# Softmax sums inside ScalarE's exponential, and layer-norm statistics moved across a block boundary, in a four-layer attention and feed-forward kernel

## The diff under test

In `attention2` VectorE's maximum is written negated, and ScalarE takes it as the bias of the exponential, which now runs tile by tile and sums its rows as it goes (`accum_out`). The probabilities stay unnormalised: TensorE transposes them after the exponential alone, and the inverse sums are applied in the residual add, which becomes one fused multiply-add for each tile. The statistics for `ffn2`'s layer norm (`vector_stats`) move from the start of `ffn2` to the end of `attention2`'s VectorE work. A root on one column is put ahead of ScalarE's last group of copies, and in `ffn2` the two roots of the layer norm come before the first weight copy. The normalised tiles of `ffn2` now lie in a buffer that held packed weights.

```diff
-def attention2(nc, sems, m, bank, given):
+def attention2(nc, sems, m, bank, given, following):
...
                 for half in range(HALVES):
-                    pe.wait_ge(s_p, half + 1)
+                    pe.wait_ge(s_exp, HT * (half + 1))
                     for j in range(HT):
                         mm = nc.tensor.transpose(bank[half][:, j * P:(j + 1) * P], p[:, half * HT + j, :], m.ident[:, :])
...
                 for half in range(HALVES):
-                    act.wait_ge(s_shift, half + 1)
-                    nc.scalar.activation(half_of(p, half), half_of(p, half), ACT.Exp).then_inc(s_exp, 1)
+                    act.wait_ge(s_top, half + 1)
+                    for j in range(half * HT, (half + 1) * HT):
+                        nc.scalar.activation(p[:, j, :], p[:, j, :], ACT.Exp, bias=top[:, j:j + 1],
+                                             accum_out=total[:, j:j + 1]).then_inc(s_exp, 1)
...
                 keep_weights(1)
+                nc.scalar.activation(root[:, :], m.eps[:, 0:1], ACT.Sqrt)
                 keep_weights(2)
...
-                    link(nc.vector.tensor_reduce(top[:, tiles], own, X, ALU.max))
-                    nc.vector.tensor_tensor(own, own, top[:, tiles].unsqueeze(2).broadcast_to([P, HT, P]), ALU.subtract).then_inc(s_shift, 1)
-
-                def normalised(half):
-                    own = half_of(p, half)
-                    tiles = slice(half * HT, (half + 1) * HT)
-                    dve.wait_ge(s_exp, half + 1)
-                    link(nc.vector.tensor_reduce(total[:, tiles], own, X, ALU.add))
-                    link(nc.vector.reciprocal(total[:, tiles], total[:, tiles]))
-                    link(nc.vector.tensor_tensor(total[:, tiles], total[:, tiles], valid[:, tiles], ALU.mult))
-                    nc.vector.tensor_tensor(own, own, total[:, tiles].unsqueeze(2).broadcast_to([P, HT, P]), ALU.mult).then_inc(s_p, 1)
+                    nc.vector.tensor_reduce(top[:, tiles], own, X, ALU.max, negate=True).then_inc(s_top, 1)
+
+                def inverse():
+                    dve.wait_ge(s_exp, NT)
+                    link(nc.vector.reciprocal(total[:, :], total[:, :]))
+                    link(nc.vector.tensor_tensor(total[:, :], total[:, :], valid[:, :], ALU.mult))
...
-                for half in range(HALVES):
-                    normalised(half)
+                inverse()
                 given.decode(dve, 1)
                 scaled(1, 0)
                 for i in range(NT // 2):
                     dve.wait_ge(s_o, i + 1)
-                    xs = m.x_all[:, 2 * i:2 * i + 2, :].rearrange("p j n -> p (j n)")
-                    nc.vector.tensor_tensor(xs, xs, bank[2 + i][:, :], ALU.add).then_inc(s_x, 1)
+                    for t in range(2 * i, 2 * i + 2):
+                        nc.vector.scalar_tensor_tensor(m.x_all[:, t, :], bank[2 + i][:, t % 2 * D:(t % 2 + 1) * D], total[:, t:t + 1],
+                                                       m.x_all[:, t, :], ALU.mult, ALU.add).then_inc(s_x, 1)
                 scaled(1, 1)
                 given.decode(dve, 2)
                 for half in range(2):
                     scaled(2, half)
+                dve.wait_ge(s_x, NT)
+                for half in range(HALVES):
+                    following[half].vector_stats(nc, dve, m.x_all[:, half * HT:(half + 1) * HT, :])
...
-def ffn2(nc, sems, m, bank, following):
+def ffn2(nc, sems, m, bank, norms, following):
...
-                weights_high(0)
                 for half in range(HALVES):
                     norms[half].scalar(nc, act, m.eps)
+                weights_high(0)
                 turned_high(0)
...
-                for half in range(HALVES):
-                    norms[half].vector_stats(nc, dve, m.x_all[:, half * HT:(half + 1) * HT, :])
                 norms[0].vector_rstd(nc, dve)
                 for j in range(HT):
                     norms[0].vector_xn(nc, m.x_all, j)
...
+            xn = m.packed[:, 1, :].bitcast(F32).rearrange("p (j n) -> p j n", n=D)
+            norms = [Norm(nc, until_ffn2, sems, f"f2_{half}", xn[:, half * HT:(half + 1) * HT, :]) for half in range(HALVES)]
+            attention2(nc, sems, m, bank, weights, norms)
+            ffn2(nc, sems, m, bank, norms, queries)
```

More of the change, by code:

```diff
@@ L1482, in attention2 @@
         valid = sb("a2_valid", [P, NT])
+        root = sb("a2_sqrt_warm", [P, 1])
         w = sb("w2_f32", [P, 2 * NI])
@@ L1489, in attention2 @@
         s_chain = sems("a2_chain")
-        s_shift = sems("a2_shifted")
+        s_top = sems("a2_top")
         s_exp = sems("a2_exp")
-        s_p = sems("a2_probs")
         s_pT = sems("a2_pT_psum")
@@ L1817, in split @@
             return Split(lambda part: sb(f"f2_{name}_{part}", shape, F32R))
-        norms = [Norm(nc, ctx, sems, f"f2_{half}") for half in range(HALVES)]
         xT = split("xT", [P, KD, T])
@@ L2619, in program @@
             queries = Attention3Input(nc, until_ffn2, later, m)
-            attention2(nc, sems, m, bank, weights)
-            ffn2(nc, sems, m, bank, queries)
+            xn = m.packed[:, 1, :].bitcast(F32).rearrange("p (j n) -> p j n", n=D)
+            norms = [Norm(nc, until_ffn2, sems, f"f2_{half}", xn[:, half * HT:(half + 1) * HT, :]) for half in range(HALVES)]
+            attention2(nc, sems, m, bank, weights, norms)
+            ffn2(nc, sems, m, bank, norms, queries)
             sems.close()
```

## The computation

```python
def _L2_xattn_ref(hidden_states, memory_tokens, memory_mask):
    B, S, D = hidden_states.shape
    scale = 1.0 / jnp.sqrt(jnp.asarray(D, hidden_states.dtype))
    scores = jnp.einsum('bsd,bmd->bsm', hidden_states, memory_tokens) * scale
    neg_inf = jnp.asarray(-1e+30, scores.dtype)
    scores = jnp.where(memory_mask[:, None, :], scores, neg_inf)
    attn = jax.nn.softmax(scores, axis=-1)
    readout = jnp.einsum('bsm,bmd->bsd', attn, memory_tokens)
    valid_b = jnp.any(memory_mask, axis=-1)
    out = jnp.where(valid_b[:, None, None], readout, jnp.zeros_like(readout))
    return out
...
    x = x + _L2_xattn_ref(_layernorm(x, axis=-1), ctx_2048, mask_BxS2_bk0)
    x = x + _L2_ffn_ref(_layernorm(x, axis=-1), L2_ffn_gate_W_packed, L2_ffn_gate_scales, ...)
```

## The kernel as it stood

| | before |
|---|---|
| median of 3 runs | 939.94 us (939.28 to 940.9) |
| the profiled execution, its own time | 940.08 us |
| its span in the profile | 938.3 us |
| mean granted TensorE clock | 0.818 |
| busy: PE / DVE / ACT / POOL | 745.0 / 730.0 / 524.7 / 207.1 us |

### Its profile

How to read it: one execution, slowest core, us unless ns; L and a number is a source line. 1 busy time by engine, 2 the same in 40 slices (tenths; PEclk the granted TensorE clock), 3 DMA queues, 4 the chain that set the end, 5 groups by cost and what they waited for, 6 DMA issues and landing times. The chain is left out here.

```text
span 938.3 us, 15915 instructions
## 1 busy us (share of the span) xinstructions
PE 745.0 (79%) x5931; PEld 495.3 (53%) x5935; DVE 730.0 (78%) x1312; ACT 524.7 (56%) x825; POOL 207.1 (22%) x286
## 2 busy tenths in 40 slices
PE   5966746777776647995659998996999969899997
PEld 4753412333332324774548886773333335788886
DVE  5997569999999985988968857877788644788776
ACT  1495348887787844862446655443655654334332
POOL 2800067766667640001000000003301100000000
PEclk9997955555555557996869999997999979999999
DMA  9368135655655620111000198300221011111101
GB/s 317 123 114 165 46 58 89 110 102 100 106 93 90 113 46 12 35 35 23 0 1 1 31 170 132 75 1 1 57 50 36 4 52 34 52 51 51 36 16 46
DMA packets 150077, 62.70 MB, mean 67 GB/s; under 512 B 118896, under 2 KB 145648, under 8 KB 150000
## 3 DMA queue, kind: packets, MB, share of 16 engines
q1 hardware_dynamic: 148784, 61.39, 31.2%
q10 hardware_dynamic: 1216, 0.30, 0.1%
HBM read 26.67 MB, written 7.41 MB: 36 GB/s over the span
## 5 line engine op out<-in xcount | busy, mean ns | idle before, releaser
L1022 ACT ACTIVATE a_probs_pair<-banks,a_bias,a_qscale 128x1024 uint8<-128x1024 f32 x128 | 154.4, 1208 | 41.3 <-DVE a_bias L1070 35.2
L1066 DVE TENSOR_REDUCE a_top<-banks 128x1 f32<-128x1024 f32 x128 | 155.6, 1216 | 10.8 <-PE banks L921 10.8
L905 POOL CAST a_probsT<-a_probs_pairT 128x1024 bf16<-128x1024 uint8 x128 | 128.5, 1042 | 56.4 <-DMA a_probs_pairT<-a_probs_pair 29.3
L921 PE MATMUL banks<-kT,a_qT 48*128 48x512 bf16 x256 | 77.5, 605 | 56.7 <-ACT a_probs_pair L1022 53.4
L1774 DVE TENSOR_REDUCE a_negtop<-banks 128x4 bf16<-128x1024 f32 x64 | 76.9, 1216 | 23.8 <-PE banks L1762 22.9
L2220 ACT ACTIVATE a_e<-banks 128x1024 f32<-128x1024 f32 x64 | 65.5, 1023 | 43.4 <-PE banks L2164 43.3
L921 PEld LDWEIGHTS banks<-kT,a_qT 48*128 48x128 bf16 x256 | 13.4, 101 | 92.6 <-ACT a_probs_pair L1022 83.4
L932 PEld LDWEIGHTS banks<-v,a_probsT 128*128 128x128 bf16 x1024 | 35.6, 106 | 45.2 <-issue 24.3
L2500 DVE SCALAR_TENSOR_TENSOR x<-banks,f_comb,x 128x256 f32<-128x256 f32 x128 | 55.5, 476 | 0.2 <-PE banks L2381 0.2
L2414 ACT ACTIVATE f_silu<-banks 128x512 f32<-128x512 f32 x34 | 20.3, 598 | 61.1 <-PE banks L2350 61.1
L1898 PE MATMUL banks<-f_xT_high,f_w_high 128*128 128x512 f32 x128 | 51.9, 405 | 2.7 <-DVE f_xT_low L1988 2.7
(11 more groups left out here) (318 smaller groups left out, 1804.2 us busy)
## 6 DMA issues: line engine op xcount, KB each, us to landing
f_w_raw<-in_L_ffn_experts_gate_up SPq DMA_DIRECT2D x16, 256.0 KB, 2.7
k_parts_dram<-a_kop SPq DMA_DIRECT2D x4, 768.0 KB, 10.4
a_kop<-k_parts_dram SPq DMA_DIRECT2D x2, 1536.0 KB, 19.3
w2T<-in_L_ffn_w_gating SPq DMA_DIRECT2D x2, 1024.0 KB, 11.0
f_w_raw<-in_L_ffn_experts_down SPq DMA_DIRECT2D x16, 128.0 KB, 2.7
q_parts_dram<-a_parts SPq DMA_DIRECT2D x16, 96.0 KB, 2.3
w_packed<-q_parts_dram SPq DMA_DIRECT2D x8, 192.0 KB, 3.5
q_parts_dram<-a_parts_late SPq DMA_DIRECT2D x16, 96.0 KB, 1.9
```

The source lines that it names most:

```text
L905: nc.gpsimd.tensor_copy(aT[:, k % NV, e_, :, :].rearrange("p c q -> p (c q)"), twoT[:, k % NA, :, :].rearrange("p c q -> p (c q)").bitcast(U8)
L921: mm = nc.tensor.matmul(bank[2 * (u % NS) + c][:, :], qT[rows, j % 2, h, :], m.kT[rows, h, :], start=True, stop=True)
L1022: nc.scalar.activation(two[:, k % NA, :].bitcast(U8).rearrange("p (n two) -> p n two", two=2)[:, :, u % 2], m.two_banks[u % NS][:, :], ACT ...
L1066: nc.vector.tensor_reduce(top[:, at], m.two_banks[u % NS][:, :], X, ALU.max, negate=True).then_inc(s_top, 1)
```

## Expected

VectorE was taken to set the pace in attention2, with weight turns on TensorE and ScalarE behind it, and again at ffn2's start. Gains of 1.9 + 3.1 = 5.0 us gave 935.0 us, between 932.3 and 938.0.

## Timing with the edit

The edit saved 0.76% of the run time.

The changed kernel took 931.85 us (median of 10 runs, 929.71 to 934.75), the kernel before 940.09 us in the same comparison (10 runs, 936.43 to 940.97). The ratio is 0.9924 with a 95% interval of 0.9909 to 0.9939: 7.1 us less, between 5.7 and 8.6. The profiled execution took 934.36 us, with a span of 932.6 us.

What follows compares the result with a forecast made beforehand.

Steps and rivals of the forecast that it cites:

- The start of ffn2: From ffn2's first instruction to its first matmul: only a root and a reciprocal precede the normalised tiles, 3.1 us gained.
- VectorE's lost work in attention2 is not all gained: Before attention2's residual: 4.5 us less VectorE work, not all counted, since VectorE now waits for the context products.
- eight weight turns: On TensorE ahead of attention2's context products: they move by only 1.4 us, so products start near 458.3 instead of 459.72.
- The size of that term: End of attention2's residual adds: the last ends near 463.0 instead of 465.0 us, 1.9 us gained, carried to attention2's end.
- The fused adds: Attention2's residual: eight at 476 ns take 3.8 us, paced by the products, where four additions took 2.48.
- The strongest way to a slower kernel: TensorE's clock at half speed through context products (3.7 us more) and 10 us longer in ffn2 (5 more): near 943.6.

## Afterwards

### Why the prediction had the mechanism right and the size too small

The change made the kernel 7.1 us faster (interval 5.7 to 8.6), where 5.0 were forecast. The measured 931.85 us lie 0.45 us below the forecast range of 932.3 to 938.0; that range was counted from 939.94 us for the kernel before, and the measured ratio of 0.9924 on that gives 932.8. The main cause is that VectorE was the chain at two places and lost work at both. Counted from the mask reduction at the start of attention2 to the end of the kernel, the traces show 6.33 us less: 2.78 up to the end of attention2, 3.10 from there to ffn2's first matmul and 0.45 behind it. With the new softmax alone the kernel took 3.35 us less by this count, with the moved statistics alone 3.02.

- **The start of ffn2: 3.1 us forecast, 3.1 found.** The argument was that the statistics fit into VectorE's idle time while ScalarE still copies weights, and that VectorE carries what is saved to the first matmul. From ffn2's first instruction to its first matmul it was 8.83 us before and 5.73 after, and 5.73 again with this part alone. The early root, which brings the table load into a wait of ScalarE, is needed to get there: without it the table load of 1.28 us stood bare and the way was 7.01 us. To the end of the kernel only 0.48 us of this were left, and the run times (932.64 us without it, 4 runs) do not tell the two kernels apart. The new order of roots and first weight copy (0.91 us) was not tried alone. The Trainium skill, "ScalarE: Activation LUTs", section "What ACT_TABLE_LOAD costs", gives 1283 ns for the load, with which the trace agrees, and a drain of about 1380 ns on top; here the root followed 0.01 us behind the load and the way grew by 1.28 us, so this case shows no such drain.

- **VectorE's lost work in attention2 is not all gained: right.** The forecast said that the context products, behind eight weight turns, would now hold VectorE up. Up to its decode of the next weights VectorE was 4.40 us earlier (about 4.5 forecast); it then waited 1.04 us for the products, where it had sat idle 0.04 before, and the eight fused adds gave back 0.91, so 2.48 were left. With the two row sums (1.41 us) put back on VectorE the wait vanished and the residual ended only 0.27 us later, so that much of the removed work had bought next to nothing.

- **The size of that term: 1.9 us forecast, 2.78 found, and this is the step that failed.** The products were taken to move by 1.4 us, like the first dequantisation (1.37 found), but they moved by 1.83. The forecast had the eight weight turns ahead of them take as long as before; they took 6.22 us instead of 6.68. TensorE ran at the half clock (1.2 GHz) for a shorter time in them: the granted clock was 0.56 for 3.6 us where it had been 0.54 for 5.5 us, before it rose to 1.00. This was no chance of one execution: in the traces of all four kernels with the new softmax the turns took 6.11 to 6.27 us, in the two with the old one 6.68 and 6.74. Another 0.3 us came at attention2's end, where the last turns ran at a granted clock of 0.78 in place of 0.71; from the start of the last dequantisation to ffn2's first instruction it is 9.58 to 9.78 us with the new softmax and 9.88 and 9.93 with the old. What makes the clock rise sooner no run isolates. The fused adds were a smaller miss. Their price of 476 ns each was right, but they overlap, so eight took 3.39 us and not 3.8; since the products pace them, it was 4.64 us from the products' start to the last add's end where the forecast has 4.7. The last 0.1 us is rounding: an end at 463.0 instead of 465.0 is 2.0 us, not 1.9.

- **A term that the sum left out: 0.45 us behind ffn2's first matmul.** Of it 0.23 us came inside ffn2, nearly all in the first unit, which ran at half clock for 4.8 us instead of 5.3. The other 0.22 came behind ffn2, in code that is the same in all kernels; the five other kernels were there 0.06 to 0.66 us shorter than the kernel before, so this is no gain that can be put down to the change.

- **The strongest way to a slower kernel did not happen.** TensorE's clock was feared to stay low through the context products and into ffn2. It moved the other way: 1.00 in the products, and half speed for a shorter time in ffn2. The forecast took the clock for a risk alone and put nothing for it into its sum.

- **What stays open.** The 6.33 us of the two traces lie inside the measured interval of 5.7 to 8.6; the 0.8 us up to its middle are not explained. The traced execution of the changed kernel (934.36 us) was 2.5 us slower than its median, that of the kernel before (940.08) at its median. Instructions that are the same in all kernels had the mask reduction begin between 437.78 and 440.51 us in the six profiled executions. They part in the opening: between 54 and 90 us the granted clock was 0.88 in the earliest one and 0.75 in the changed kernel, the latest; over all six it falls from 0.88 to 0.75 in the same order in which the mask reduction comes later. The same eight matmuls there (L440) took 2.45 us in the earliest and 3.40 in the changed kernel. That the clock is the cause of this spread is argued from those numbers, not isolated. The Trainium skill, "TensorE: Matmul & The Clock Gate", "Part 1: The HAM clock gate", says that the number of matmuls at the low clock varies from run to run of one kernel; these traces show the like in code that they share, by the granted clock, and do not count matmuls.

### What to carry to other kernels

Price removed work only up to the next thing that the engine will wait for: here 4.40 us of VectorE's lead became 2.48, because another engine's queue and a dearer fused add stood behind it. Work that needs only finished data, such as statistics, can move across a block boundary into a wait that is already there: here that took 3.1 us out of the way to the next block's first matmul. When a change moves TensorE's work, ask what its clock will do, in both directions: here the same turns became 0.46 us shorter. Where identical code differs by 2.7 us between executions, count from an instruction that both kernels share, ahead of the change, and compare the parts that way; what is then left between traces of the same code (up to 0.66 us here) is the least difference that such a count can show.

### What the runs showed of the hardware that was not expected

Each exponential with an accumulated output is followed by a second ScalarE instruction. Timeline of the changed kernel:

```profile
448.74 0.40 ACT L1580 ACTIVATE a_p<-a_p,a_top 128x128 f32<-128x128 f32 x1 [0.40 <-DVE a_top L1635]
449.05 0.19 ACT L1580 ACTIVATION_READ_ACCUMULATOR a_p<-a_p,a_top 128x1 f32 x1
449.14 0.39 ACT L1580 ACTIVATE a_p<-a_p,a_top 128x128 f32<-128x128 f32 x1
```

One exponential of 128 columns takes 0.40 us and its accumulator read 0.19, with overlaps, so a tile takes 0.40 us from start to start (448.74 to 449.14). Four tiles and their sums thus take about 1.6 us of ScalarE where one exponential of 512 columns took 0.63. Most of the difference is the splitting: in the run with the row sums on VectorE, four exponentials of 128 columns without an accumulated output took 1.28 us. It cost nothing here, since ScalarE was done by 450.4 and its next copy came at 452.12.
